# A graph-transformer layer on one core: the prologue of its software pipeline written as one list of steps per engine

## The chip, the core and the metric

The kernel runs on one core of a Trainium2 chip. The core has five engines with queues of their own: TensorE (matmul, and transposes as matmuls with an identity), VectorE, ScalarE, GpSimd and SyncE (which here only issues transfers). Each works through its own instructions in order; between engines there are only semaphores. The metric is the device time of one execution in microseconds, as the median of several runs.

## What is computed

64 graphs of 128 nodes with 256 features go through one layer of attention with 8 heads of 32 features and a mask and bias from the adjacency, then through an MLP of 1024 hidden features:

```python
nx = _ln(x, ln1_g, ln1_b)
q = (nx @ wq + bq); k = (nx @ wk + bk); v = (nx @ wv + bv)   # split into 8 heads
bias = where(adj > 0, 0.1 * adj * adj, -inf)
attn = softmax(q @ k.T / sqrt(32) + bias)
x1 = x + ((attn @ v) @ wo + bo)
n2 = _ln(x1, ln2_g, ln2_b)
out = x1 + gelu(n2 @ w1 + b1) @ w2 + b2
```

All of it is float32, and the matrix products keep that precision in a special way (below).

## The kernel before

**Tiling.** A unit is two graphs: two tiles of 128 rows, 256 rows. There are 32 units. Each product with a weight matrix is made as three fp32r matmuls: the operands are split into a high part (a cast) and a low part (the rest), and low·high, high·low and high·high are summed (`split_product`, L154, and `split_product_rows`, L159). So each activation that is multiplied by a weight has a cast on ScalarE (for the hidden layer on VectorE) and a subtraction on VectorE behind it. The weights are split once: `weight_high` and `weight_high_plain` on ScalarE, `weight_low` (L699, which also multiplies by the layer norm's gain) and `weight_low_plain` (L588) on VectorE. Biases that stand behind a layer norm are products of its shift with the raw weights: `bias_behind` (L286) into PSUM, then `bias_column` (L711) on VectorE. The output bias needs the v bias first (matmul at L435, `bo_row` on VectorE); the hidden layer's bias is made in four quarters.

**Steps of a unit.** VectorE: `ln1_stats`, `ln1_apply` (nx), `edges` (the mask and bias tile). GpSimd: `rstd1` between the two. TensorE: `nx_transpose` into bank 1 of `step`, ScalarE `nxT_high`, VectorE `nxT_low`, TensorE `project_qk` for k (bank 1) and q (bank 0) and `project_v` (into bank 0 of `att`), ScalarE `k_out` and `q_out`, VectorE `v_out`. Then `scores` into the four banks of `att`, VectorE `score_max` in four parts, ScalarE `softmax` in four parts, VectorE `sums_inverse`, GpSimd `scale_prob`, TensorE `prob_transpose` in four parts, VectorE `probT_out`, TensorE `weigh_values` into `mix`, ScalarE `oT_high`, VectorE `oT_low`, TensorE `project_out` into `mix`, VectorE `residual` and `ln2_stats`, GpSimd `rstd2`, VectorE `ln2_apply` (n2), TensorE `n2_transpose`, the split, `mlp_up` in four pieces, ScalarE GELU, VectorE `h_high` and `h_low`, TensorE `mlp_down` in four pieces, VectorE `y_out`. GpSimd also adds the output bias to the residual (`add_bo`) and b2 to x1 (`add_b2`).

**Pipeline.** Slot s handles the attention of unit s, the projections of unit s+1, the first layer norm and transposes of units s+2 and s+3, the output projection of unit s-1 and the MLP of units s-2 and s-3. One function `slot` per engine writes a slot's steps in a fixed order; `has(k)` says whether unit s+k exists. Slots -3 to 3 are written out, slots 4 to 27 run in a hardware loop of two slots a turn, the rest is written out again. What is done once (weight splits, biases) hangs in the written slots at `if s == ...`:

```python
def pipeline(eng, slot):
    for s in range(-3, FIRST):
        slot(UNIT * s, s % 2, lambda k: 0 <= s + k < NP, s)
```

In that prologue VectorE splits wq and wk in slot -2, wv in slot -1, wo at the end of slot 0, and w1 and w2 in one block near the end of slot 1, ahead of `ln2_apply(0)`; ScalarE makes the high part of w1 in slot 0 and of w2 in slot 1. `bias_column` of v stands behind `v_out(0)`.

**Loads.** SyncE issues x of units 0 and 1, the columns, the adjacency, the rows, w1 and w2 (1 MB each) and two residual tiles, then waits for `ln1_apply(0)` and loads x of unit 2; ScalarE issues wq, wk, wv and wo. In each slot SyncE waits in order for an `ln1_apply`, an `edges` and a `residual` before it loads the next x, adjacency and residual tile.

## Time and profile before

| | us |
|---|---|
| median of 3 runs | 743.91 (743.64 to 744.27) |
| the profiled execution | 742.87 |
| its span, first to last instruction | 741.1 |
| TensorE busy | 720.8 |
| VectorE busy | 605.6 |
| ScalarE busy | 487.4 |
| GpSimd busy | 281.6 |

The busy time of an engine is an average over stages with different limits. The profile also has the instructions in order of time, with the idle time of the engine before each and what ended it. Times there count from the start of the span.
### The profile page before, as it was taken

The page shows a single profiled execution, that of the slowest core. Times are in us where ns is not written, and L with a number is a line of the kernel's source. Part 1 is how long each engine was busy: PE and PEld are TensorE (multiplying, and loading weights), DVE is VectorE, ACT ScalarE, POOL GpSimd, SP SyncE. Part 2 cuts the span into 40 slices and gives each one's busy share as a digit, 9 for nine tenths or more (in the row PEclk, how much of TensorE's full clock was granted, in tenths as well). Part 3 has the DMA queues.
Part 4 walks back from the last instruction along what each step waited for, and adds up shares of the span by engine and source line. Part 5 has one row for each costly group of instructions (what it writes and reads, how often), then busy time and mean ns, then how long its engine had stood idle before and what let it go on. Part 6 is the DMA issues. An engine that isn't in the chain of part 4 may idle for free.

```text
span 741.1 us, 22059 instructions
## 1 busy us (share of the span) xinstructions
PE 720.8 (97%) x7484; PEld 703.5 (95%) x7484; DVE 605.6 (82%) x2160; ACT 487.4 (66%) x1574; POOL 281.6 (38%) x328
## 2 busy tenths in 40 slices
PE   6879999999999999999999999999999999999998
PEld 6768999999999999999999999999999999999998
DVE  4898879878788887879888788987879888877874
ACT  3656777656676765777766577765667676667731
POOL 1364422344432344432334442334443234443420
PEclk9999999999999999999999999999999999999999
DMA  8011111111110011111101111011111001111000
GB/s 284 24 37 37 52 48 27 29 49 50 50 50 21 28 50 50 50 50 28 42 28 50 50 50 36 30 34 50 50 50 50 21 28 51 37 37 30 16 16 30
DMA packets 37539, 33.23 MB, mean 45 GB/s; under 512 B 2304, under 2 KB 37120, under 8 KB 37504
## 3 DMA queue, kind: packets, MB, share of 16 engines
q1 hardware_dynamic: 36416, 31.74, 14.2%
q10 hardware_dynamic: 1088, 1.05, 0.4%
q8 instruction: 19, 0.31, 0.2%
q14 instruction: 16, 0.13, 0.1%
HBM read 24.39 MB, written 8.39 MB: 44 GB/s over the span
## 4 chain that ended last, share of the span: by engine, by line
PE 92%; DVE 3%; DMA 1%; issue 1%; ACT 1%; SPq 1%; POOL 0%; DVEq 0%; ACTq 0%; POOLq 0%
PE step L154 29%; PE mlp L159 25%; PE att L329 7%; PE mix L154 6%; PE mix L159 6%; PE att L159 5%; PE att L320 5%; PE mix L340 4%; PE step L356 3%; PE step L294 2%; DMA x_in<-in_x_dram 1%; DVE sneg L639 1%; ACT prob L534 1%; SPq L186 0%; DVE probT L650 0%
## 5 line engine op out<-in xcount | busy, mean ns | idle before, releaser
L259 POOL TENSOR_TENSOR prob<-prob,rinv 128x512 f32<-128x512 f32 x128 | 130.5, 1041 | 400.7 <-DVE rinv L646 400.7
L534 ACT ACTIVATE prob<-sneg,mneg 128x128 f32<-128x128 f32 x512 | 198.4, 391 | 4.1 <-DVE mneg L639 2.6
L159 PE MATMUL mlp<-w_lo,h_hi 128*128 128x256 f32 x512 | 147.0, 287 | 0.0
L159 PE MATMUL mlp<-w_hi,h_hi 128*128 128x256 f32 x512 | 144.8, 283 | 0.0
L159 PE MATMUL mlp<-w_hi,h_lo 128*128 128x256 f32 x512 | 144.7, 283 | 0.0
L526 ACT ACTIVATE h<-step,bias_col 128x256 f32<-128x256 f32 x192 | 79.0, 472 | 86.5 <-DVE h_lo L588 43.5
L639 DVE CUSTOM_DVE_ANT_0 sneg<-att,edge_bias 128x128 f32<-128x128 f32 x512 | 114.6, 284 | 0.8 <-issue 0.8
L154 PE MATMUL step<-n2T_hi,w_lo 128*128 128x256 f32 x384 | 111.0, 289 | 1.5 <-ACT qT L512 1.5
L588 DVE TENSOR_TENSOR h_lo<-h,h_hi 128x512 fp32r<-128x512 f32 x128 | 98.6, 771 | 15.2 <-DVE h_hi L683 3.2
L154 PE MATMUL step<-n2T_hi,w_hi 128*128 128x256 f32 x384 | 108.5, 283 | 0.0
L154 PE MATMUL step<-n2T_lo,w_hi 128*128 128x256 f32 x384 | 108.3, 282 | 0.0
L159 PEld LDWEIGHTS mlp<-w_lo,h_hi 128*128 128x128 f32 x512 | 98.0, 191 | 0.0
L159 PEld LDWEIGHTS mlp<-w_hi,h_lo 128*128 128x128 f32 x512 | 97.8, 191 | 0.0
L159 PEld LDWEIGHTS mlp<-w_hi,h_hi 128*128 128x128 f32 x512 | 97.8, 191 | 0.0
L534 ACT ACTIVATION_READ_ACCUMULATOR prob<-sneg,mneg 128x1 f32 x512 | 97.0, 190 | 0.0
L650 DVE COPY probT<-att 128x512 f32<-128x512 f32 x128 | 79.4, 679 | 21.3 <-PE att L329 21.1
L683 DVE CAST h_hi<-h 128x512 fp32r<-128x512 f32 x128 | 61.8, 483 | 37.7 <-ACT h L526 37.7
L154 PEld LDWEIGHTS step<-n2T_hi,w_lo 128*128 128x128 f32 x384 | 73.4, 191 | 1.7 <-issue 1.7
L154 PEld LDWEIGHTS step<-n2T_lo,w_hi 128*128 128x128 f32 x384 | 73.5, 191 | 0.0
L154 PEld LDWEIGHTS step<-n2T_hi,w_hi 128*128 128x128 f32 x384 | 73.4, 191 | 0.0
L503 ACT CAST nxT_hi<-step 128x512 fp32r<-128x512 f32 x32 | 18.8, 586 | 80.4 <-PE step L294 80.4
L526 ACT ACT_TABLE_LOAD x30 | 38.5, 1283 | 40.8 <-PE step L154 40.5
(105 smaller groups left out, 1908.8 us busy)
## 6 DMA issues: line engine op xcount, KB each, us to landing
x_in<-in_x_dram SPq DMA_DIRECT2D x32, 256.0 KB, 2.7
x_res<-in_x_dram SPq DMA_DIRECT2D x32, 256.0 KB, 2.7
out_dram<-y SPq DMA_DIRECT2D x32, 256.0 KB, 2.2
adj_in<-in_adj_dram SPq DMA_DIRECT2D x32, 128.0 KB, 2.5
w_raw<-in_L_gnn_w_dram SPq DMA_DIRECT2D x2, 1024.0 KB, 10.8
wq_raw<-in_L_gnn_wq_dram ACTq DMA_DIRECT2D x1, 256.0 KB, 3.9
wk_raw<-in_L_gnn_wk_dram ACTq DMA_DIRECT2D x1, 256.0 KB, 4.2
wv_raw<-in_L_gnn_wv_dram ACTq DMA_DIRECT2D x1, 256.0 KB, 5.2
```

The source lines that it names most:

```text
L154: mm = nc.tensor.matmul(psum, l[:, k, n_from:n_to], r, start=first and t == 0, stop=last and t == 2)
L159: mm = nc.tensor.matmul(psum, l, r[:, k, :], start=first and t == 0, stop=last and t == 2, skip_group_check=skip)
L259: pool.tensor_tensor(prob[:, j, heads, :], prob[:, j, heads, :], rinv[:, j, heads].unsqueeze(2).to_broadcast([P, 4, P]), ALU.mult).then_in ...
L320: mm = nc.tensor.matmul(att[:, hh % HC, c0:c0 + P], qT[r0:r0 + HD, hh // HC, j * P:(j + 1) * P], kT[r0:r0 + HD, hh // HC, j * P:(j + 1) * ...
L329: mm = nc.tensor.transpose(att[:, 2 * j + half, i * P:(i + 1) * P], prob[:, j, 4 * half + i, :], ident[:, :])
L340: mm = nc.tensor.matmul(mix[p0:p0 + HD, c0:c0 + P], v[par][:, j, hh * HD:(hh + 1) * HD], probT[:, j, hh, :], start=True, stop=True, tile_p ...
L526: act.activation(h[:, cc % 2, i, :], bank[:, i * T:(i + 1) * T], ACT.Gelu, bias=bias_col[:, 3 * DC + c:3 * DC + c + 1]).then_inc(a_h, 1)
L534: e = act.activation(prob[:, j, hh, :], sneg[:, j, hh, :], ACT.Exp, bias=mneg[:, j, hh:hh + 1], scale=-1.0, accum_out=lsum[:, j, hh:hh + 1])
L588: return dve.tensor_tensor(out_, full, high.bitcast(F32), ALU.subtract)
L639: i = dve.tensor_tensor_reduce(out=sneg[:, j, hh, :], in0=att[:, hh % HC, c0:c0 + P], in1=edge_bias[:, j, :], scale=-1.0, scalar=3e38, op0 ...
L650: dve.tensor_copy(probT[:, j, 4 * half:4 * half + 4, :], att[:, 2 * j + half, :].rearrange("p (h q) -> p h q", h=4)).then_inc(d_probT, QUA ...
L683: dve.tensor_copy(h_hi[:, 2 * cc:2 * cc + 2, :], h[:, cc % 2, :, :]).then_inc(d_hhi, 2)
```

## The change

The loop and the tail stay as they are. For TensorE, ScalarE, VectorE and GpSimd the slots -3 to 3 are replaced by a function `prologue` that lists the steps one by one; SyncE keeps its order. The helpers are the same, with three differences: `weight_low` and `weight_high` take a range of rows, so that w1 is split in two pieces and w2 in two halves; `project_v` and `v_out` are told their bank, and v of unit 0 goes to `mix` instead of `att`; and the bias columns of q, k and v have semaphores of their own (`d_bq`, `d_bk`, `d_bv`). TensorE begins with 16 transposes of the identity into `att` that nobody reads. The diff, cut to its core:

```diff
         def pipeline(eng, slot):
-            for s in range(-3, FIRST):
-                slot(UNIT * s, s % 2, lambda k: 0 <= s + k < NP, s)
...
-            def project_v(g):
+            def project_v(g, bank):
...
+            def prologue():
+
+                pe.wait_ge(p_ident, 1)
+                for _ in range(16):
+                    nc.tensor.transpose(att[:, 0, 0:P], ident[:, :], ident[:, :])
...
+                project_v(0, mix)
+                pe.wait_ge(a_qk, 4)
+                nx_transpose(1 * UNIT)
+                scores(0)
+                pe.wait_ge(dma_w["wo"], 16)
+                pe.wait_ge(d_bv, 1)
+                bias_out()
+                project_qk(1 * UNIT, "wk", 1)
+                pe.wait_ge(d_score, 8)
+                project_v(1 * UNIT, att[:, 0, :])
+                project_qk(1 * UNIT, "wq", 0)
...
+                project_out(1 * UNIT)
+                pe.wait_ge(d_wlo, 7)
+                pe.wait_ge(a_qk, 32)
+                mlp_up(0, 0, step[:, 0, :])
+                mlp_up(0, 1, step[:, 1, :])
+                pe.wait_ge(d_v, 32)
+                prob_transpose(2 * UNIT, 0, 0)
+                prob_transpose(2 * UNIT, 0, 1)
+                mlp_up(0, 2, mix)
+                pe.wait_ge(a_h, 2)
+                mlp_up(0, 3, step[:, 0, :])
...
-            def weight_high(n, gain):
+            def weight_high(n, gain, k0, k1):
 
                 act.wait_ge(dma_w[n], 16)
-                for k in range(DC):
+                for k in range(k0, k1):
...
+                nxT_high(2 * UNIT)
+                weight_high_plain("w2", 0, FC // 2)
+                act.wait_ge(s_score, 16)
+                k_out(2 * UNIT)
+                softmax(1 * UNIT, 0)
+                oT_high(0)
...
+                q_out(2 * UNIT)
+                weight_high("w1", 2, 1, 2)
+                nxT_high(3 * UNIT)
+                weight_high("w1", 2, 0, 1)
+                n2T_high(0)
...
+                softmax(2 * UNIT, 3)
+                weight_high_plain("w2", FC // 2, FC)
+                gelu(0, 0, step[:, 0, :])
...
-            def v_out(g, par):
+            def v_out(g, par, bank):
...
+            def prologue():
+                dve.wait_ge(dma_cols, 16)
+                ln1_stats(0, 0)
+                weight_low("wq", 1, 0, 0, DC)
+                ln1_apply(0, 0)
...
+                edges(0)
+                ln1_stats(2 * UNIT, 0)
+                nxT_low(1 * UNIT)
+                score_max(0, 0)
+                bias_column(2, mlp[:, 0:DC], d_bv)
+                score_max(0, 1)
...
+                ln1_apply(2 * UNIT, 0)
+                sums_inverse(0, 0)
+                v_out(0, 0, mix)
+                ln1_stats(3 * UNIT, 1)
+                v_out(1 * UNIT, 1, att[:, 0, :])
+                edges(1 * UNIT)
+                sums_inverse(0, 1)
...
+                probT_out(0, 1, 1)
+                ln1_apply(3 * UNIT, 1)
+                weight_low_plain("w2", 5, 0, FC // 2)
+                score_max(1 * UNIT, 0)
...
+                ln2_apply(0)
+                nxT_low(3 * UNIT)
+                hidden_bias()
+                score_max(2 * UNIT, 0)
...
+                oT_low(1 * UNIT)
+                weight_low("w1", 7, 2, 0, 1)
+                weight_low("w1", 6, 2, 1, 2)
+                ln1_apply(4 * UNIT, 0)
```

The order of instructions at three places follows. In these rows an instruction of VectorE named ISA is a part of `score_max`, and "waits" names the semaphores ahead of it.

TensorE, from the bias product of v to the first projection of unit 1, before:

```order
L286 MATMUL mlp<-cols_in,wv_raw 128x1 [waits d_bcol,dma_wv]
L286 MATMUL mlp<-cols_in,wv_raw 128x1 x3
L294 MATMUL step<-ident,nx 128x128 [waits d_nx,a_qk]
L294 MATMUL step<-ident,nx 128x128 x3
L320 MATMUL att<-kT,qT 128x128 [waits a_qk,d_v]
L320 MATMUL att<-kT,qT 128x128 x15
L154 MATMUL step<-nxT_hi,wk_lo 128x256
```

and now, from the transposes of unit 1:

```order
L323 MATMUL step<-ident,nx 128x128 [waits d_nx,a_qk]
L323 MATMUL step<-ident,nx 128x128 x3
L349 MATMUL att<-kT,qT 128x128 [waits a_qk]
L349 MATMUL att<-kT,qT 128x128 x15
L409 MATMUL mlp<-wo_raw,bias_col 128x256 [waits d_bv,dma_wo]
L409 MATMUL mlp<-wo_raw,bias_col 128x256
L155 MATMUL step<-nxT_hi,wk_lo 128x256
```

The scores of unit 0 no longer wait for v, and the product with the v bias, which stood behind all projections of unit 1, now stands ahead of them with its wait for `d_bv`.

VectorE, from the edge tile of unit 0 to the first score maxima, before:

```order
L627 SCALAR_TENSOR_TENSOR edge_bias<-adj_m,adj_e 128x256
L593 BN_STATS st<-x_in 128x6 x2
L598 BN_AGGR mv<-st 128x2 x2
L618 COPY v<-att 128x512
L711 TENSOR_TENSOR bias_col<-mlp,cols_in 128x2
L588 TENSOR_TENSOR nxT_lo<-step,nxT_hi 128x512
L639 ISA sneg,mneg<-att,edge_bias 128x128
```

and now:

```order
L778 SCALAR_TENSOR_TENSOR edge_bias<-adj_m,adj_e 128x256
L744 BN_STATS st<-x_in 128x6 x2
L749 BN_AGGR mv<-st 128x2 x2
L739 TENSOR_TENSOR nxT_lo<-step,nxT_hi 128x512
L790 ISA sneg,mneg<-att,edge_bias 128x128
...
L790 ISA mneg 128x1
L862 TENSOR_TENSOR bias_col<-mlp,cols_in 128x2
L790 ISA sneg,mneg<-att,edge_bias 128x128
```

The copy of v has gone behind the maxima, and the v bias column behind the first four of them; the statistics of unit 2 still stand ahead.

VectorE, from the copies of unit 1's probabilities on, before:

```order
L650 COPY probT<-att 128x512 x4
L699 SCALAR_TENSOR_TENSOR w_lo<-w_raw,cols_in,w_hi 128x1024 x2
L588 TENSOR_TENSOR w_lo<-w_raw,w_hi 128x2048
L678 TENSOR_SCALAR n<-x,mv,rs 128x256 x2
L588 TENSOR_TENSOR nxT_lo<-step,nxT_hi 128x512
```

and now:

```order
L801 COPY probT<-att 128x512 x4
L829 TENSOR_SCALAR n<-x,mv,rs 128x256 x2
L739 TENSOR_TENSOR nxT_lo<-step,nxT_hi 128x512
L875 TENSOR_TENSOR bias_col<-mlp,cols_in 128x8
...
L739 TENSOR_TENSOR oT_lo<-mix,oT_hi 128x512
L850 SCALAR_TENSOR_TENSOR w_lo<-w_raw,cols_in,w_hi 128x1024 x2
L755 TENSOR_SCALAR nx<-x_in,mv,rs 128x256 x2
```

The low part of w1 moved from ahead of n2 of unit 0 to behind the maxima of unit 2, and w2 is no longer next to it: its halves stand ahead of the maxima of unit 1 and behind the first `h_high`.

## Rows read from the trace of the kernel before

**Rows 1.** The page, part 1: busy time, share of the span and instructions of each engine.
```profile
PE 720.8 (97%) x7484; PEld 703.5 (95%) x7484; DVE 605.6 (82%) x2160; ACT 487.4 (66%) x1574; POOL 281.6 (38%) x328
```

**Rows 2.** Busy time by stretch: start:end, length, busy (x instructions) per engine, clock, DMA share.
```profile
0.00:63.14 63.14, 46.34 (x441) 42.71 (x441) 48.04 (x192) 36.79 (x130) 23.83 (x33) 0.97 0.34 107
63.14:94.00 30.86, 30.86 (x307) 30.41 (x308) 24.77 (x80) 19.50 (x58) 15.40 (x18) 1.00 0.13 41
54.00:55.00 1.00, 1.00 (x7) 1.00 (x6) 1.00 (x10) 0.21 (x1) 0.00 (x0) 0.50 0.00 0
```

**Rows 3.** Timeline of TensorE: start, length, line, what, and the idle time before it.
```profile
19.77 1.17 PE L320 MATMUL att<-kT,qT 32*128 32x128 f32 x32 [0.91 <-DVE v L618]
...
24.69 0.39 PE L159 MATMUL att<-wv_lo,nxT_hi 128*128 128x256 f32 x1 [0.70 <-DVE mneg L639]
...
26.23 1.03 PE L435 MATMUL mlp<-wo_raw,bias_col 128*128 128x256 f32 x4
...
32.79 1.17 PE L320 MATMUL att<-kT,qT 32*128 32x128 f32 x32 [0.75 <-DVE probT L650]
...
53.59 1.11 PE L356 MATMUL step<-ident,n 128*128 128x128 f32 x4 [2.71 <-DVE n L678]
...
63.14 0.36 PE L154 MATMUL step<-n2T_hi,w_lo 128*128 128x256 f32 x1 [1.55 <-ACT qT L512]
```

**Rows 4.** Timeline of VectorE from the third x tile on to the first softmax pass.
```profile
18.00 0.75 DVE L593 BATCH_NORM_STATS2 st<-x_in 128x6 f32<-128x256 f32 x2 [4.50 <-DMA x_in<-in_x_dram]
...
19.06 0.66 DVE L618 COPY v<-att 128x512 f32<-128x512 f32 x1
...
21.17 0.29 DVE L639 CUSTOM_DVE_ANT_0 sneg<-att,edge_bias 128x128 f32<-128x128 f32 x1 [0.79 <-issue]
...
24.55 0.73 DVE L604 TENSOR_SCALAR nx<-x_in,mv,rs 128x256 f32<-128x256 f32 x2
...
27.40 0.66 DVE L618 COPY v<-att 128x512 f32<-128x512 f32 x1
...
28.51 0.20 DVE L646 RECIPROCAL rinv<-lsum 128x8 f32<-128x8 f32 x1
```

**Rows 5.** Timeline of VectorE over slot 1 and into slot 2.
```profile
34.20 0.68 DVE L588 TENSOR_TENSOR nxT_lo<-step,nxT_hi 128x512 fp32r<-128x512 f32 x1
34.80 0.28 DVE L639 CUSTOM_DVE_ANT_0 sneg<-att,edge_bias 128x128 f32<-128x128 f32 x1
...
38.77 0.73 DVE L604 TENSOR_SCALAR nx<-x_in,mv,rs 128x256 f32<-128x256 f32 x2
39.42 0.29 DVE L623 TENSOR_SCALAR adj_m<-adj_in 128x256 f32<-128x256 int32 x1
...
43.98 2.69 DVE L650 COPY probT<-att 128x512 f32<-128x512 f32 x4
46.59 4.09 DVE L699 SCALAR_TENSOR_TENSOR w_lo<-w_raw,cols_in,w_hi 128x1024 fp32r<-128x1024 f32 x2
50.60 2.28 DVE L588 TENSOR_TENSOR w_lo<-w_raw,w_hi 128x2048 fp32r<-128x2048 f32 x1
52.81 0.72 DVE L678 TENSOR_SCALAR n<-x,mv,rs 128x256 f32<-128x256 f32 x2
...
58.70 0.73 DVE L604 TENSOR_SCALAR nx<-x_in,mv,rs 128x256 f32<-128x256 f32 x2
```

**Rows 6.** One line's instructions, L699: duration ns min/median/max, first and last start us.
```profile
L699 DVE SCALAR_TENSOR_TENSOR wq_lo<-wq_raw,cols_in,wq_hi x2: 481/481/481, 7.3 to 7.7; 128x256 fp32r<-128x256 f32 x2
...
L699 DVE SCALAR_TENSOR_TENSOR w_lo<-w_raw,cols_in,w_hi x2: 1872/2083/2294, 46.6 to 48.4; 128x1024 fp32r<-128x1024 f32 x2
```

**Rows 7.** Timeline of GpSimd, two products of the softmax and a normalisation beside weight splits.
```profile
28.86 2.04 POOL L259 TENSOR_TENSOR prob<-prob,rinv 128x512 f32<-128x512 f32 x2 [0.21 <-DVE rinv L646]
...
47.34 2.26 POOL L252 TENSOR_TENSOR x_b<-x,rows_in 128x512 f32<-128x512 f32 x1
...
50.88 2.69 POOL L236 TENSOR_TENSOR rs<-ve,mhalf 128x2 f32<-128x2 f32 x1
```

More of the change, by code:

```diff
@@ L199, in _, with slot @@
             load_x_res(UNIT, 1)
-            def slot(g, par, has, s):
+            def slot(g, par, has):
                 if has(4) and has(2):
@@ L217, in slot @@
                     sp.dma_start(rows(outs, g - 3 * UNIT), y[1 - par][:, :, :]).then_inc(dma_out[1 - par], 16)
+            for s in range(-2, FIRST):
+                slot(UNIT * s, s % 2, lambda k: s + k >= 0)
             pipeline(sp, slot)
@@ L260, in scale_prob, with slot @@
                                        rinv[:, j, heads].unsqueeze(2).to_broadcast([P, 4, P]), ALU.mult).then_inc(p_prob, QUARTER)
-            def slot(g, par, has, s):
+            def slot(g, par, has):
                 before = g - UNIT
@@ L276, in slot @@
                     rstd1(g + 3 * UNIT)
+            def prologue():
+                rstd1(0)
+                rstd1(1 * UNIT)
+                rstd1(2 * UNIT)
+                scale_prob(0, 0)
+                rstd1(3 * UNIT)
+                scale_prob(0, 1)
+                pool.wait_ge(d_bo, 1)
+                add_bo(0, 0)
+                scale_prob(1 * UNIT, 0)
+                scale_prob(1 * UNIT, 1)
+                rstd2(0)
+                rstd1(4 * UNIT)
+                add_b2(0, 0)
+                add_bo(1 * UNIT, 1)
+                add_bo(2 * UNIT, 0)
+                scale_prob(2 * UNIT, 0)
+                scale_prob(2 * UNIT, 1)
+                rstd1(5 * UNIT)
+                rstd2(1 * UNIT)
+                add_bo(3 * UNIT, 1)
+                add_b2(1 * UNIT, 1)
+                scale_prob(3 * UNIT, 0)
+                scale_prob(3 * UNIT, 1)
+                rstd1(6 * UNIT)
+                add_b2(2 * UNIT, 0)
+                rstd2(2 * UNIT)
+            prologue()
             pipeline(pool, slot)
@@ L376, in mlp_down, with bias_out, slot @@
                 mm.then_inc(s_down, 2)
+            def bias_out():
+                for k in range(DC):
+                    mm = nc.tensor.matmul(mlp[:, 0:D], bias_col[:, 2 * DC + k:2 * DC + k + 1].to_broadcast([P, P]),
+                                          raw["wo"][:, k, :], start=(k == 0), stop=(k == DC - 1))
+                mm.then_inc(s_bo, 1)
             def bias_quarter(i):
                 bias_behind(mlp[:, 0:FC], "w1", 3, i * FC // 4, (i + 1) * FC // 4).then_inc(s_b1, 1)
-            def slot(g, par, has, s):
+            def slot(g, par, has):
                 before, ahead, two_ago, three_ago = g - UNIT, g + UNIT, g - 2 * UNIT, g - 3 * UNIT
-                if s == -1:
-                    pe.wait_ge(dma_w["wk"], 16)
-                    bias_behind(mix[:, 0:DC], "wk", 1, 0, DC).then_inc(s_bcol, 1)
-                if s == 0:
-                    pe.wait_ge(d_v, UNIT)
                 if has(0):
@@ L482, in _ @@
+            prologue()
             pipeline(pe, slot)
@@ L540, in oT_high, with slot @@
                 act.copy(oT_hi[:, :, :, :], mix[:, :].rearrange("p (j c q) -> p j c q", j=GG, c=DC)).then_inc(a_oThi, UNIT)
-            act.wait_ge(dma_cols, 16)
-            def slot(g, par, has, s):
+            def slot(g, par, has):
                 before, ahead, two_ago, three_ago = g - UNIT, g + UNIT, g - 2 * UNIT, g - 3 * UNIT
@@ L583, in _ @@
+            prologue()
             pipeline(act, slot)
@@ L694, in y_out, with weight_low @@
                                   ALU.add).then_inc(d_y, UNIT)
-            def weight_low(n, nth, gain):
+            def weight_low(n, nth, gain, k0, k1):
                 dve.wait_ge(a_whi, nth)
-                for k in range(DC):
+                for k in range(k0, k1):
                     i = dve.scalar_tensor_tensor(out=lo[n][:, k, :], in0=raw[n][:, k, :],
@@ L711, in bias_column, with scale_bq, row_bo, hidden_bias @@
                 dve.tensor_tensor(bias_col[:, c0:c0 + DC], psum, cols_in[:, 4 * DC + c0:5 * DC + c0],
-                                  ALU.add).then_inc(d_bcol, 1)
-            def slot(g, par, has, s):
+                                  ALU.add).then_inc(semaphore, 1)
+            def scale_bq():
+                dve.wait_ge(d_bq, 1)
+                dve.tensor_scalar(bq_scaled[:, :], bias_col[:, 0:DC], SCALE, None, ALU.mult).then_inc(d_bq, 1)
+            def row_bo():
+                dve.wait_ge(s_bo, 1)
+                dve.tensor_tensor(bo_row[:, :], mlp[:, 0:D], rows_in[:, 0:D], ALU.add).then_inc(d_bo, 1)
+            def hidden_bias():
+                dve.wait_ge(s_b1, 4)
+                dve.tensor_tensor(bias_col[:, 3 * DC:], mlp[:, 0:FC], cols_in[:, 7 * DC:], ALU.add).then_inc(d_b1, 1)
+            def slot(g, par, has):
                 before, ahead, two_ago, three_ago = g - UNIT, g + UNIT, g - 2 * UNIT, g - 3 * UNIT
@@ L792, in _ @@
+            prologue()
             pipeline(dve, slot)
```

307 lines of the change are left out of this document (221 added, 86 removed).

## The prediction

> **What bounds the kernel now.** I read the busy shares first: TensorE is busy for 720.8 of 741.1 us [rows 1], so about 20 us of the span are open to any edit that leaves the matrix work alone. Then the busy time by stretch: in the first 63.14 us TensorE is busy 46.34 us, and from there to 94 us it has no idle time at all [rows 2]; the loop and the tail aren't touched. So the change can move only one thing: the moment at which TensorE reaches the first piece of the up projection of unit 0. Before, that is 63.14 us [rows 3]. By then the same work has been issued in both orders: the projections of units 0 to 3, scores 0 to 2, both halves of attention of units 0 and 1, the output projections 0 and 1, all bias products. What follows is dense in the old kernel. The gain is therefore 63.14 us less the new time of that instruction, less any idle time that the new order leaves after it.
>
> Of the 16.8 us idle before 63.14, 4.9 are the first loads. The rest is some twelve gaps of 0.3 to 2.7 us. The longest sits before the transposes of n2, which wait for VectorE while it makes the low parts of w1 and w2 in one block of 6.2 us [rows 3]; the next, 1.55 us, waits for qT at 63.14. TensorE also ran at half speed around the first one: granted clock 0.50 from 54 to 55 us, that is 1.2 instead of 2.4 GHz [rows 2].
>
> **The early part: nothing is won before the third x tile lands.** VectorE stands idle for 4.50 us until 18.00, waiting for x of unit 2 [rows 4]. Its load is issued after the first normalised tile, behind 2 MB of w1 and w2, in both kernels. The new order puts the first layer norm of unit 0 behind the small columns (about 0.6 us later) and w_q's low half ahead of it; all of that ends by about 14 us and then VectorE stands at the same load, ln1_stats of unit 2, with nxT_low(1) and the first score maxima queued behind it. I take 18.00 for it again. The same holds for the sixteen identity transposes and for v of unit 0 in the mix bank: they bring TensorE through scores(0) at about 16 us instead of 20.9, but the score maxima can't start before VectorE is free. Worth of this part: nothing on TensorE's side, and 1.5 us on VectorE's, since v_out no longer stands between (score maxima at 19.66 instead of 21.17 [rows 4]).
>
> The new order adds a wait here: bias_out of TensorE needs the v bias column, and VectorE makes that behind its first four maxima. Queued behind it on TensorE are all projections of unit 1. TensorE thus idles from about 16 to 20.65 us, 4.7 us. A pause of 2.71 us left the clock at half [rows 2, 3]; this one is longer, so I expect about 3 us at half clock behind it (before, it was back at full some 2.9 us after 53.59). That costs about 1.5 us on TensorE.
>
> The Trainium skill, TensorE: Matmul & The Clock Gate, "What's actually happening", says that the array is throttled when idle and that activity releases it. That speaks for the transposes as a warm-up and against the pause behind scores(0), which would undo them. By the rule the warm-up lets the first projections run at full clock, and the pause puts the next ones back to half; the sum below counts no gain from the one, and for the other goes by the rows above.
>
> **The ledger of VectorE.** From 18.00 on VectorE is the engine that nearly always has work, and the up projection needs its last weight split. I add its work in the new order up to the end of w1's low half, each cost being the start of one row to the start of the next.
>
> First stretch: ln1_stats(2) 19.06-18.00 = 1.06; nxT_low(1) 34.80-34.20 = 0.60; the maxima of unit 0, 24.55-21.17 = 3.38, and a bias column 0.1. Then the set that stood from 24.55 to 28.51 (ln1_apply, edges, an inverse, ln1_stats, v_out, bo_row): 3.96. One more v_out and inverse, 0.8. Four copies of probT, 46.59-43.98 = 2.61, with some waiting in it. nxT_low(2) 0.60, ln1_apply(3) 39.42-38.77 = 0.65, and the first half of w2: half of 52.81-50.60, 1.10. Sum 14.86 [rows 4, 5].
>
> Second stretch, from the maxima of unit 1 through its copies: 46.59-34.80 = 11.79, less the ln1_apply that now stands earlier, 0.65: 11.14 [rows 5].
>
> Third: ln2_apply(0), nxT_low(3), the b1 column, the maxima of unit 2, oT_low(1), n2T_low(0), the same set as from 52.81 to 58.70: 5.89 [rows 5].
>
> Fourth: the low half of w1. It took 46.59 to 50.60, 4.0 us. The trace prices it from two sides. The pieces of w_q with 256 columns took 0.481 us, and halves of other weights go at one column in about 1.04 ns (w2's 2048 in 2.28 us against 512 in 0.68), which makes 1.28 us of 1024 columns, 2.5 us for the two. The measured ones took 1.87 and 2.29 [rows 5, 6], while GpSimd made x1 + b2, itself 2.26 us long; beside w2's low half its small power op took 2.69 us [rows 7]. In the new order GpSimd has done its adds by about 50 us and then waits for the inverse of unit 2, which VectorE makes behind w1. So I take 2.5, and keep 4.0 for the range.
>
> The Trainium skill, SBUF, "Who interferes with whom", says a VectorE instruction with two inputs in SBUF and a GpSimd instruction that reads SBUF exclude each other. The trace agrees with its sign in the 2.26 and 2.69 us above; by that rule alone the split costs its undisturbed time whenever GpSimd is idle, which is the lower end.
>
> Sum of work: 14.86 + 11.14 + 5.89 + 2.5 = 34.4, so 52.4 us if VectorE never waited. **Its waits.** v_out(1) needs project_v(1). TensorE restarts at 20.65; bias_out takes 1.03, the key projection and project_v some 1.4 each (project_v's start at 24.69 and the next at 26.23 [rows 3] hold it). At full clock that ends at 24.6, at half clock throughout at 28.4; with 3 us at half clock, at 26.2. VectorE is there at 25.5: wait 0.9. The copies and nxT_low(2) around the second product of unit 0 (GpSimd's two halves take 2.04 us [rows 7], so probabilities are ready at about 30.45): 0.3. residual(0) behind project_out(0), and the inverse and last copy of unit 1 behind ScalarE's softmax: 0.4. Maxima of unit 2 behind scores(2): 0.1. Together 1.7.
>
> 52.4 + 1.7 = 54.1, and 0.05 until TensorE starts: **54.15 us**. TensorE's own line is close behind: it would finish project_out(1) at about 53.6, so a VectorE faster than this ledger buys little. Gain: 63.14 - 54.15 = 9.0 us. Scores come at about 32.5 (before 32.79 [rows 3]) and 45.4 us, the n2 transposes at about 46.6 instead of 53.59: most of the gain arises there, as the weight pieces no longer stand ahead of ln2_apply.
>
> **After it.** From 54 us on I find each operand of TensorE ready: the second half of w2 is needed by the down projection's third piece only; GELU's table load sits after the softmax of unit 2 at about 57 us, and the first h at 59 is wanted at 59. That is the tightest place. x_res of unit 3 now loads behind edges(3), at about 67 us, and holds up GpSimd's add_bo(3) and add_b2(1) until about 72; residual(2), which needs them, comes at about 76. I cost this at nothing; if one of these covers is gone, it is 0.5 to 2 us.
>
> The profiled execution took 742.87 us for a span of 741.1; it would become 742.87 - 9.0 = 733.9. The median stands 1.0 above it: 743.91 - 9.0 = **734.9 us**.
>
> **The rivals.** (1) Handoffs: several waits of a hand-written order come out longer, or w1 stays at 4.0. Each wait lands on VectorE's line in full. w1 alone gives 736.4, with 2 us of waits behind it 738.5. For it speaks that this line has under 2 us of slack; against it, that the costs are measured ones. Chance 0.25. (2) A shorter line: x lands earlier, or the clock holds so that v_out(1) never waits. Then TensorE's own line decides, some 0.5 to 2.5 us better: 732.4 to 734.4. Chance 0.13. (3) Off the path: the loop starts with an engine so far behind that the gain is idled away by slot 5, leaving 742.5 to 744. For it: VectorE is busy 24.77 of 30.86 us after the prologue [rows 2], so backlog drains slowly; against it: that is still a fifth of slack, and the tail of its list isn't longer. Chance 0.04. (4) Slower: the pause behind scores(0) drops the clock, and the short waits after it keep it at half. TensorE has some 31 us of work from 20.65 to the up projection; at half rate that is 31 us more, less some 2 us of waits that this swallows, which puts it at about 83 instead of 63.14 and the whole near 764. The point of decision: 9 us are eaten when 18 us of work run at half rate. Against it: gaps of up to 1.55 us left the clock at full in the old run, and it came back within 3 us of dense work. Chance 0.03.
>
> **How the numbers follow.** Forecast 734.9 with chance 0.55, its own range 733.4 to 736.4. With rival 1 up to 738.5 and rival 2 down to 732.4, the range is 732.2 to 738.6; outside it lie rivals 3 and 4 and the far ends of 1 and 2. A measurement of this kernel can tell 0.2%, 1.5 us. Faster 0.93, within 0.04, slower 0.03.
>
> **What would show it.** First x-bound stop of VectorE ending at 18.0; first maxima at 19.7; TensorE idle from 16 to 20.7 ahead of bias_out, with half-rate matmuls behind; second scores at 32.5, third at 45.4; n2 transposes near 46.6; w1's two low pieces at 1.25 us each with GpSimd idle; up projection at 54.2; no idle TensorE after that. A third tile landing late, or waits over 1 us in TensorE's list after 21 us, would make it wrong.

## The result, and the profile after

| | before | after |
|---|---|---|
| median, us | 743.77 (742.34 to 744.27, 4 runs) | 733.82 (732.75 to 736.67, 4 runs) |
| the profiled execution | 742.87 | 732.75 |
| its span | 741.1 | 731.0 |
| start of the up projection | 63.14 | 53.05 |

The ratio is 0.9868, with a 95% interval of 0.9848 to 0.9889. The medians differ by 9.95 us and the profiled executions by 10.12 us. In the profile the span became 10.1 us shorter and the up projection starts 10.09 us earlier; from it to the last instruction there are 678.0 us in both kernels.

The page of the changed kernel, part 1 (it answers to rows 1):

```profile
PE 722.6 (99%) x7500; PEld 706.1 (97%) x7500; DVE 602.9 (82%) x2161; ACT 487.9 (67%) x1575; POOL 279.5 (38%) x328
```

Busy time by stretch, columns as in rows 2. The third stretch is VectorE's line from the third x tile to the end of w1's low half:

```profile
0.00:53.05 53.05, 48.13 (x456) 45.30 (x457) 41.81 (x179) 34.08 (x121) 20.22 (x32) 1.00 0.38 120
53.05:94.00 40.95, 40.95 (x440) 40.05 (x439) 37.45 (x139) 31.59 (x105) 16.72 (x19) 1.00 0.14 41
17.39:52.87 35.48, 32.20 (x373) 29.58 (x372) 33.29 (x153) 27.33 (x106) 16.77 (x20) 1.00 0.11 35
```

Ahead of the up projection TensorE is idle for 4.9 us instead of 16.8, and behind it not at all. VectorE is busy 33.29 of 35.48 us.

The timeline of TensorE (answers to rows 3):

```profile
1.61 3.68 PE L480 MATMUL att<-ident 128*128 128x128 f32 x16 [1.61 <-POOL ident L231]
5.08 1.71 PE L315 MATMUL mlp<-cols_in,wq_raw 128*128 128x1 f32 x8
...
13.92 0.41 PE L155 MATMUL step<-nxT_lo,wq_hi 128*128 128x256 f32 x1
14.13 0.41 PE L155 MATMUL step<-nxT_hi,wq_hi 128*128 128x256 f32 x1
...
14.68 0.28 PE L155 MATMUL step<-nxT_hi,wq_hi 128*128 128x256 f32 x1
14.80 0.28 PE L155 MATMUL step<-nxT_hi,wq_lo 128*128 128x256 f32 x1
...
17.47 1.17 PE L349 MATMUL att<-kT,qT 32*128 32x128 f32 x32
20.18 1.10 PE L409 MATMUL mlp<-wo_raw,bias_col 128*128 128x256 f32 x4 [1.54 <-DVE bias_col L862]
...
31.12 1.17 PE L349 MATMUL att<-kT,qT 32*128 32x128 f32 x32
...
44.52 1.17 PE L349 MATMUL att<-kT,qT 32*128 32x128 f32 x32 [0.16 <-DVE probT L801]
45.62 0.66 PE L385 MATMUL step<-ident,n 128*128 128x128 f32 x4
...
52.93 0.28 PE L160 MATMUL mix<-wo_hi,oT_hi 128*128 128x256 f32 x1
53.05 0.34 PE L155 MATMUL step<-n2T_hi,w_lo 128*128 128x256 f32 x1
```

The gain builds up by stage: the scores of unit 1 come 1.67 us earlier than before, the transposes of n2 7.97 us, the up projection 10.09 us [rows 3]. At 13.92 to 14.13 the matmuls step by 0.21 us, at 14.68 to 14.80 by 0.12 us: the array ran at 1.2 GHz until 14.35 and at 2.4 after it. The pause before `bias_out` is 1.54 us, and the transposes of n2 have no wait ahead of them where 2.71 us stood [rows 3]. The window row of 11 to 14 us:

```profile
11.00:14.00 3.00, 3.00 (x14) 3.00 (x15) 2.26 (x8) 0.44 (x1) 1.63 (x2) 1.00 1.08 368
```

The granted clock reads 1.00 in it although the steps are those of half clock. So ahead of a record's first change I go by the steps.

The timeline of VectorE (answers to rows 4 and 5):

```profile
17.39 0.75 DVE L744 BATCH_NORM_STATS2 st<-x_in 128x6 f32<-128x256 f32 x2 [1.65 <-DMA x_in<-in_x_dram]
...
19.04 0.28 DVE L790 CUSTOM_DVE_ANT_0 sneg<-att,edge_bias 128x128 f32<-128x128 f32 x1
...
24.89 0.25 DVE L749 BATCH_NORM_AGGREGATE mv<-st 128x2 f32<-128x6 f32 x2 [0.15 <-DVE st L744]
25.06 0.66 DVE L769 COPY v<-att 128x512 f32<-128x512 f32 x1
...
31.15 1.22 DVE L739 TENSOR_TENSOR w_lo<-w_raw,w_hi 128x1024 fp32r<-128x1024 f32 x1
32.50 0.29 DVE L790 CUSTOM_DVE_ANT_0 sneg<-att,edge_bias 128x128 f32<-128x128 f32 x1
...
44.29 0.73 DVE L829 TENSOR_SCALAR n<-x,mv,rs 128x256 f32<-128x256 f32 x2
...
50.48 2.47 DVE L850 SCALAR_TENSOR_TENSOR w_lo<-w_raw,cols_in,w_hi 128x1024 fp32r<-128x1024 f32 x2
52.87 0.73 DVE L755 TENSOR_SCALAR nx<-x_in,mv,rs 128x256 f32<-128x256 f32 x2
```

The v of unit 1 is copied at 25.06 with no wait, n2 is made at 44.29 instead of 52.81 [rows 5], and the two pieces of w1 take 2.39 us from start to start. One line's instructions (answers to rows 6), then GpSimd beside it (answers to rows 7):

```profile
L850 DVE SCALAR_TENSOR_TENSOR w_lo<-w_raw,cols_in,w_hi x2: 1275/1276/1278, 50.5 to 51.7; 128x1024 fp32r<-128x1024 f32 x2
```

```profile
46.11 2.54 POOL L248 TENSOR_TENSOR x_res<-x_res,bo_row 128x512 f32<-128x512 f32 x2
53.85 4.04 POOL L261 TENSOR_TENSOR prob<-prob,rinv 128x512 f32<-128x512 f32 x4 [5.21 <-DVE rinv L797]
```

GpSimd stood idle for 5.21 us while w1 was split, and each piece took 1.28 us instead of 1.87 and 2.29 [rows 6].

The chain of work that ended last, from the scores of unit 2 on (start, length, engine, tile and line):

```profile
44.52 1.17 PE att L349 x32
...
46.28 1.43 PE step L155 x12
...
51.79 1.42 PE mix L160 x12
```

In this stretch it is TensorE's own work, one piece behind the other, up to the up projection. VectorE's last piece of w1 is ready only just before TensorE gets there, by 0.1 to 0.2 us (52.87 to 52.95 against 53.05).

### The profile page after: what moved, and what is told of

Read it like the earlier page. It is cut to its first block, busy times and chain, and to the rows that moved or that the text cites. A ratio compares the mean times of both kernels' runs of the same rounds, so it can differ in the third digit from the quotient of the medians.

```text
span 731.0 us, 22087 instructions
## 1 busy us (share of the span) xinstructions
PE 722.6 (99%) x7500; PEld 706.1 (97%) x7500; DVE 602.9 (82%) x2161; ACT 487.9 (67%) x1575; POOL 279.5 (38%) x328
## 4 chain that ended last, share of the span: by engine, by line
PE 94%; DVE 2%; DMA 1%; SPq 1%; issue 1%; POOL 0%; DVEq 0%; POOLq 0%
PE step L155 30%; PE mlp L160 25%; PE att L358 7%; PE mix L155 6%; PE mix L160 6%; PE att L160 6%; PE att L349 5%; PE mix L369 4%; PE step L385 3%; PE step L323 2%; DMA x_in<-in_x_dram 1%; DVE sneg L790 1%; SPq L186 1%; POOL prob L261 0%; DVE v L769 0%
## 5 line engine op out<-in xcount | busy, mean ns | idle before, releaser
L834 DVE CAST h_hi<-h 128x512 fp32r<-128x512 f32 x128 | 60.0, 470 | 35.8 <-ACT h L635 35.8
## 6 DMA issues: line engine op xcount, KB each, us to landing
w_raw<-in_L_gnn_w_dram SPq DMA_DIRECT2D x2, 1024.0 KB, 10.1
```

What stands on the lines that cost most here:

```text
L834: dve.tensor_copy(h_hi[:, 2 * cc:2 * cc + 2, :], h[:, cc % 2, :, :]).then_inc(d_hhi, 2)
```

## The experiments

My theory was the prediction's: the path runs through VectorE, the gain comes from where the weight splits stand, and the sixteen transposes are worth nothing. Rivals: the transposes bring the gain (through the clock), ScalarE's new order does, or v in the mix bank. Two kinds of runs tell them apart: the new kernel with one part undone, and the old one with one part added. All tables give the median, the ratio to the old kernel on the same chip with its interval, and of the profiled execution the span and the starts of the statistics of unit 2, the first score maximum and the up projection (us).

### The start of the pipeline

Without the transposes:

```diff
-                for _ in range(16):
-                    nc.tensor.transpose(att[:, 0, 0:P], ident[:, :], ident[:, :])
```

> The changed kernel without the sixteen identity transposes. In the changed kernel the matmuls still start one every 0.213 us from 10.98 to 14.35 us and one every 0.118 only behind that, so the transposes did not lift the clock. Theory (they buy nothing): the bias product of wq starts at about 4.7 instead of 5.08, the first projection at about 10.9, scores of unit 0 end before 19, the up projection of unit 0 starts at 53.0 +- 0.3, time within 0.5 us of the changed kernel's 733.8. Rival (they bring the lift forward): the clock rises later, near 15.4 as in the kernel before, scores end near 19.6, the first maxima start 0.8 us later, time 734.6 or more.

With as many fp32r matmuls of 256 columns on ones in their place:

```diff
-                    nc.tensor.transpose(att[:, 0, 0:P], ident[:, :], ident[:, :])
+                    nc.tensor.matmul(att[:, 0, 0:T], warm[:, 0:P], warm[:, :], start=True, stop=True)
```

> The changed kernel with the sixteen transposes replaced by sixteen fp32r matmuls of 256 columns on a tile filled with ones (their result is not read). Theory (what the clock answers to is dense matmuls with wide operands, not a busy queue): the clock is at full from about 5 us, the bias products of wq, wk and wv take about 0.9 us each instead of 1.7, the first projection starts at 9.9 to 10.3 and its matmuls come every 0.118 us, scores of unit 0 end at about 16.5 to 17, but VectorE is still held by the third x tile until 17.4 to 18.0, so the up projection starts at 53.0 +- 0.3 and the time stays at 733.8 +- 0.7; TensorE idles about 3 us ahead of bias_out and the clock falls to half there. Rival 1 (the clock falls back during the bias products): pace 0.213 again at 11. Rival 2 (TensorE's early line counts): time 1 to 2 us lower.

With v of unit 0 in `att` again, so that the scores wait for its copy:

```diff
-                project_v(0, mix)
+                project_v(0, att[:, 0, :])
...
+                pe.wait_ge(d_v, 8)
                 scores(0)
...
                 ln1_stats(2 * UNIT, 0)
+                v_out(0, 0, att[:, 0, :])
                 nxT_low(1 * UNIT)
...
-                v_out(0, 0, mix)
```

> The changed kernel with v of unit 0 back in the att bank, so that scores of unit 0 wait for v_out(0), which VectorE makes right behind the statistics of unit 2. Theory: VectorE's line from the landing of the third x tile to the first maxima is 0.6 us of v_out and about 1.2 us of waiting for TensorE longer, less the 0.6 us that v_out no longer takes later: the first maxima start about 3.0 us behind the landing instead of 1.7, and the time is 735.0. TensorE's pause there is over 2 us, and if the clock falls with it, up to 1 us more. Rival (no effect, since the ledger's waits take it in): 733.8.

And the changed kernel a second time:

> The changed kernel once more, on the chip of the next three, so that they can be compared. Theory (the landing of the third x tile, behind w2, moves the whole run, and what moves it is not the kernel): single times spread over 2 us or more and median 733.5 to 735; the span less the landing is 713.6 to 714.5. Rival: spread of a few tenths.

| | median | ratio | span | unit 2 | first maximum | up projection |
|---|---|---|---|---|---|---|
| changed kernel | 733.82 | 0.9848 to 0.9889 | 731.0 | 17.39 | 19.04 | 53.05 |
| again | 734.0 | 0.9862 to 0.9892 | 730.8 | 17.14 | 18.82 | 52.85 |
| no transposes | 734.45 | 0.9852 to 0.9896 | 731.7 | 17.79 | 19.80 | 53.80 |
| dense warm-up | 734.53 | 0.9845 to 0.9893 | 733.3 | 18.93 | 20.58 | 55.34 |
| v in att | 737.24 | 0.9891 to 0.9937 | 735.7 | 18.81 | 21.97 | 57.75 |

The transposes are worth nothing that these runs can tell: 734.45 against 733.82 and 734.0. The profile does show a small effect. Without them the projections of unit 0 kept the steps of 0.21 us until 16.69 instead of 14.35, and the first maximum stands 2.01 us behind the landing of the third x tile instead of 1.65:

```profile
16.69 0.33 PE L160 MATMUL mix<-wv_lo,nxT_hi 128*128 128x256 f32 x1
```

This is one execution of each, and whether the transposes did that stays open. In four of the five, span less first maximum is 711.9 to 712.7: whatever moves the first maximum moves the end with it. Without a wait for v the maximum stands 1.65 to 2.0 us behind the landing, which came between 17.1 and 18.9 us in these five, though all issue the same loads. That could make about half of the 3.9 us between single executions of the changed kernel (732.75 to 736.67); only one of them has a profile, so this isn't shown.

The dense warm-up did raise the clock, and lost it again. Its window rows on both sides of 8.5 us:

```profile
8.20:8.50 0.30, 0.30 (x3) 0.30 (x4) 0.27 (x3) 0.00 (x0) 0.00 (x0) 1.00 0.79 150
8.50:8.75 0.25, 0.25 (x4) 0.25 (x3) 0.25 (x2) 0.00 (x0) 0.00 (x0) 0.63 0.98 246
9.00:14.00 5.00, 4.97 (x23) 4.89 (x24) 4.36 (x13) 2.54 (x6) 1.03 (x2) 0.50 1.05 381
```

Bias products, whose moving operand has one column, and 1.21 us idle lay between. So the first projections ran at half clock in all of these kernels, and the rival that I had named for this run came true. Nor did it keep to 53.0 and 733.8: x landed at 18.93, TensorE idled 2.99 us ahead of `bias_out`, and its clock was at half from 22.2 to 25.6 us:

```profile
21.72 1.56 PE L412 MATMUL mlp<-wo_raw,bias_col 128*128 128x256 f32 x4 [2.99 <-DVE bias_col L866]
```

Scores(0) ended at 18.73, nearly as in the changed kernel (18.64). So the late third tile alone made the pause long enough for the half clock that I had predicted for the changed kernel.

The v in its own bank is worth 3.3 us (737.24 against 733.9, the middle of the two runs of the changed kernel), more than the 1.5 us of one copy and more than I had expected (735.0, and up to 1 us more with the clock). The profile agrees once the late landing is taken out: from landing to last instruction there are 716.9 us, in the changed kernel 713.6. TensorE and VectorE with v in `att`:

```profile
20.59 1.17 PE L349 MATMUL att<-kT,qT 32*128 32x128 f32 x32 [2.96 <-DVE v L770]
23.12 2.04 PE L409 MATMUL mlp<-wo_raw,bias_col 128*128 128x256 f32 x4 [1.36 <-DVE bias_col L863]
```

```profile
29.73 0.69 DVE L770 COPY v<-att 128x512 f32<-128x512 f32 x1 [2.28 <-PE att L160]
```

Two pauses, 2.96 and 1.36 us, and the clock is down: `bias_out` takes 2.04 us instead of 1.10, and the copy of v(1) waits 2.28 us for its projection. That, too, is the tail that I had predicted for the changed kernel itself; the two pauses together are nearly as long as the 4.7 us that I had assumed.

### The weight splits and ScalarE's order

All low parts of w1 and w2 in one block ahead of `ln2_apply(0)`, the rest as changed (w2's second high half moves up too):

```diff
                 probT_out(1 * UNIT, 1, 1)
+                weight_low_plain("w2", 5, 0, FC // 2)
+                weight_low("w1", 7, 2, 0, 1)
+                weight_low("w1", 6, 2, 1, 2)
+                weight_low_plain("w2", 8, FC // 2, FC)
                 ln2_apply(0)
```

> The changed kernel with all low parts of w1 and w2 put back in one block ahead of ln2_apply of unit 0 (and the second high half of w2 on ScalarE ahead of it). Theory (the place of the splits is what the gain hangs on): TensorE idles 4 to 5 us ahead of the n2 transposes and its clock falls to half there, w1's low halves take about 2 us each beside GpSimd's adds, the up projection starts at 57.5 to 58.5, time 738.3 to 739.5. Rival (the gain comes from the other moves; VectorE's total work is nearly the same): up projection at about 54.2, time 735.

The old kernel with only its two splits moved, w1 ahead of `ln1_apply` of slot 2, w2 ahead of the first `h_high`:

```diff
-                if s == 1:
-                    weight_low("w1", 5, 2)
-                    weight_low_plain("w2", 6, 0, FC)
...
+                if s == 2:
+                    weight_low("w1", 5, 2)
```

> The kernel before with one part of the change alone: the low part of w1 moved behind the score maxima of unit 2 and that of w2 ahead of the first h_high, nothing else. Theory: the n2 transposes follow the bias products at about 51 instead of 53.6, the clock stays at full, and the up projection starts at about 57.5 instead of 63.14, behind ScalarE's softmax of unit 2 and k_out, q_out; time 738.2, 5.6 us of the 10. Rival A (splits are all of it): 734. Rival B (splits are only the one visible gap): 2.7 us, 741.

The same, and ScalarE's `k_out` and `q_out` of unit 3 between the quarters of the softmax of unit 2:

```diff
+                if s == 2:
+                    softmax(g, 0)
+                    k_out(ahead)
+                    softmax(g, 1)
+                    q_out(ahead)
+                    softmax(g, 2)
+                    softmax(g, 3)
```

> b_split (the kernel before with the low parts of w1 and w2 moved) plus one more part of the change: in slot 2 ScalarE makes k_out and q_out of unit 3 between the quarters of unit 2's softmax instead of behind it. In b_split TensorE stood 2.37 us ahead of the up projection waiting for qT, with VectorE's splits done 2.9 us earlier. Theory: that wait goes, and with it the fall of the clock that followed; the up projection starts 2.4 us earlier relative to the landing of the third x tile, about 1 us more at full clock behind it: 739.2 to 740. Rival (the splits already set the end and qT only hides it): 742 as b_split.

The changed kernel with that interleaving undone:

```diff
-                k_out(3 * UNIT)
                 oT_high(1 * UNIT)
                 softmax(2 * UNIT, 1)
-                q_out(3 * UNIT)
                 softmax(2 * UNIT, 2)
                 softmax(2 * UNIT, 3)
+                k_out(3 * UNIT)
+                q_out(3 * UNIT)
```

> The changed kernel with that one part undone: ScalarE makes k_out and q_out of unit 3 behind the whole softmax of unit 2. Theory: qT comes at about 55.2 instead of 51.9, TensorE idles some 2.2 us ahead of the up projection (one step from 53.05 to 55.3), time 736.0 to 737. Rival (later slack takes it in): 734.

| | median | ratio | span | first maximum | up projection |
|---|---|---|---|---|---|
| changed, splits in a block | 743.47 | 0.9983 to 1.0012 | 740.7 | 20.16 | 62.86 |
| old, splits moved | 742.52 | 0.9966 to 0.9990 | 741.7 | 22.39 | 62.41 |
| old, splits moved, ScalarE interleaved | 740.52 | 0.9947 to 0.9973 | 740.1 | 23.36 | 59.48 |
| changed, softmax first | 737.84 | 0.9903 to 0.9949 | 735.1 | 19.29 | 55.87 |

The block takes the whole gain away, 4 to 5 us more than I expected of it. Its VectorE, its GpSimd, its TensorE and the window behind:

```profile
45.42 1.22 DVE L739 TENSOR_TENSOR w_lo<-w_raw,w_hi 128x1024 fp32r<-128x1024 f32 x1
46.55 4.49 DVE L850 SCALAR_TENSOR_TENSOR w_lo<-w_raw,cols_in,w_hi 128x1024 fp32r<-128x1024 f32 x2
50.96 2.28 DVE L739 TENSOR_TENSOR w_lo<-w_raw,w_hi 128x1024 fp32r<-128x1024 f32 x1
```

```profile
47.72 4.44 POOL L248 TENSOR_TENSOR x_res<-x_res,bo_row 128x512 f32<-128x512 f32 x2
```

```profile
53.94 1.11 PE L385 MATMUL step<-ident,n 128*128 128x128 f32 x4 [7.12 <-DVE n L829]
```

```profile
52.00:56.00 4.00, 2.06 (x10) 2.06 (x11) 4.00 (x20) 0.85 (x3) 0.16 (x1) 0.50 0.00 0
```

Three costs add up. One half of w2 takes 1.22 us at 45.42, when GpSimd mostly does small things, and the other, of equal size, 2.28 us at 50.96, for half of that time beside GpSimd's adds; w1's pieces take 4.49 us for 2.55, and the two adds 4.44 us for 2.54. TensorE idles for 7.12 us, and then works at half clock.

Moving the splits in the old kernel buys only 0.8 us where I had expected 5.6. The up projection then waits for something else:

```profile
62.41 0.55 PE L154 MATMUL step<-n2T_hi,w_lo 128*128 128x256 f32 x1 [2.37 <-ACT qT L512]
```

ScalarE made qT of unit 3 behind all of softmax(2). The profiled execution, the slowest of ten, also had two stretches at half clock in it that the old kernel's has not: from 21.0 to 24.4 us behind a pause of 2.27 us, and from 31.2 to 34.6 us:

```profile
31.50:34.00 2.50, 2.50 (x14) 2.50 (x13) 2.07 (x4) 0.00 (x0) 2.36 (x4) 0.50 0.00 0
```

With ScalarE interleaved the wait for qT is gone and the up projection starts 2.9 us earlier, but two new waits stand behind it:

```profile
63.28 0.39 PE L154 MATMUL mix<-n2T_hi,w_lo 128*128 128x256 f32 x1 [0.77 <-DVE x L668]
...
67.62 0.65 PE L329 MATMUL att<-ident,prob 128*128 128x128 f32 x4 [1.33 <-POOL prob L259]
```

They are 2.1 us, and the span is only 1.6 us shorter than with the splits alone; by the medians the kernel is 2.5 us under the old one's 743.04 beside it. The reverse shows the same wait in the changed kernel:

```profile
55.87 0.55 PE L155 MATMUL step<-n2T_hi,w_lo 128*128 128x256 f32 x1 [2.43 <-ACT qT L621]
56.22 0.41 PE L155 MATMUL step<-n2T_lo,w_hi 128*128 128x256 f32 x1
```

2.43 us idle and then half clock (0.41 long, steps of 0.21), together 3.8 us; I had expected 2.2 to 3.2. So, against 733.9, the parts cost 9.6 (splits), 3.9 (ScalarE) and 3.3 us (v) when each is undone alone, 16.8 for a gain of 9.9; added to the old kernel the splits bring 0.8 us and the splits with ScalarE's part 2.5. The landing of the third x tile isn't what makes these differences. From the first maximum, which stands behind the landing, to the last instruction there are 719.9 us in the old kernel, 719.3 with its splits moved and 716.7 with ScalarE's part too; and 712.0 in the changed one, 715.8 with softmax first and 720.5 with the block. They are waits in a row on one path, and a part pays in full only once the next wait is gone too. Which of the other moves bring the rest when added to the old kernel was not run.

### Beyond the change

The rest asks what bounds the prologue now. First: no transposes, the bias product of v behind scores(0), and x of unit 2 loaded between w1 and w2:

```diff
-            for n, w in (("w1", w1), ("w2", w2)):
...
+            sp.wait_ge(d_nx, UNIT)
+            sp.sem_inc(sp_alone, 1)
+            load_x(2 * UNIT, 0)
+            sp.dma_start(raw["w2"][:, :, :], w2.rearrange("(k p) n -> p k n", p=P)).then_inc(dma_w["w2"], 16)
```

> The changed kernel with three more moves: no identity transposes; the bias product of wv behind the scores of unit 0 instead of ahead of its projections; x of unit 2 loaded ahead of w2. Theory (VectorE's stretch from the third x tile on is what sets the end): its statistics of unit 2 no longer wait, the first maxima are bound by TensorE's scores at about 18.1 to 18.6, each run alike whatever the landing of w2, the clock stays at full since the pause behind the scores is filled; up projection at 52.3 to 52.8, time 732.3 to 733.2. Rival (moving the load only trades waits): 733.8, or later if w2 lands too late for its high part at 28.

This with w2's low halves late (behind the first `h_high` and behind n2's second low part), so that 1.1 us leave VectorE's line:

```diff
-                weight_low_plain("w2", 5, 0, FC // 2)
```

> a_best with the low half of w2 off VectorE's line ahead of the up projection: its first half behind the first h_high, its second ahead of h_low(0, 2). Theory (VectorE's work up to the end of w1's low half is the bound): 1.1 us less work, but TensorE's own line and qT take over about 0.8 us earlier, so the up projection starts at 52.2 to 52.6 instead of 53.05, less up to 0.4 us of a new wait ahead of mlp_down(0, 0): 731.7 to 732.5. Rival (TensorE's own line already sets it): 732.5 or later.

The first with dense matmuls on ones in three groups of 16, 8 and 10, around the bias products and behind the first transposes:

```diff
+                warm_up(8)
                 pe.wait_ge(p_ident, 1)
                 nx_transpose(0)
+                warm_up(10)
```

> a_best (no transposes, wv's bias product behind the scores, x of unit 2 ahead of w2) with dense matmuls of 256 columns on a tile of ones in three groups: 16 at the start, 8 behind the bias product of wk, 10 behind the transposes of unit 0. Theory (dense work lifts the clock by 6 us, and what let it fall in a_dense_warm were the bias products and the pause after them): with the gaps filled the first projections run at full clock, scores of unit 0 end about 1 to 1.5 us earlier, and since VectorE no longer waits for x there, the maxima and the end do too: 731.2 to 731.9 against 732.5 of a_best. Rival: the clock falls during the bias products anyway and the added matmuls delay the projections: 733 to 734.

And both together:

> Both of these together. If VectorE's line from the first maxima on is the bound, the two gains add: 730.5 to 731.5. If one takes the other's place, the better of the two.

| | median | ratio | span | unit 2 | first maximum | up projection |
|---|---|---|---|---|---|---|
| early load | 732.52 (732.34 to 732.77) | 0.9829 to 0.9874 | 731.0 | 14.98 | 19.07 | 53.06 |
| and w2 late | 733.42 | 0.9853 to 0.9884 | 730.9 | 15.01 | 18.66 | 52.65 |
| and warm | 731.52 | 0.9829 to 0.9865 | 729.7 | 15.33 | 17.80 | 51.81 |
| both | 731.48 (730.52 to 731.67) | 0.9828 to 0.9855 | 728.7 | 14.86 | 16.52 | 50.51 |

With the early load the tile is there by 14.98, and the first maximum still comes at 19.07. VectorE with the early load:

```profile
14.98 0.74 DVE L745 BATCH_NORM_STATS2 st<-x_in 128x6 f32<-128x256 f32 x2
...
18.46 0.69 DVE L740 TENSOR_TENSOR nxT_lo<-step,nxT_hi 128x512 fp32r<-128x512 f32 x1 [2.33 <-ACT nxT_hi L613]
```

It now waits for TensorE, which reaches the transposes of unit 1 at 17.08 because its first projections run at half clock. What the load seems to gain is evenness: four times within 0.43 us, where the changed kernel spread over 3.9 and 1.9 (with w2 late they spread over 1.0). With both limits gone (TensorE reaches the first projections at full clock) the maximum comes at 16.52 and the up projection at 50.51. TensorE of the last version:

```profile
10.17 0.39 PE L157 MATMUL step<-nxT_hi,wk_lo 128*128 128x256 f32 x1 [0.34 <-DVE nxT_lo L751]
17.66 1.10 PE L415 MATMUL mlp<-wo_raw,bias_col 128*128 128x256 f32 x4 [0.44 <-DVE bias_col L874]
```

It ran beside the second run of the changed kernel on the same chip and is 2.5 us below it (731.48 against 734.0); its slowest time, 731.67, is under the other's fastest, 732.57. So it beats both kernels. Its profiled execution is the fastest of five, and the clock need not hold in the others: in the profiled one of the kernel above it, with the same warm-up, it fell at about 9 us and was back by 12.

w2 late gave nothing, where I had expected 731.7 to 732.5: from first maximum to up projection there are 33.99 us with the half on VectorE's line and 33.99 without it. VectorE where the half used to be:

```profile
32.12 0.29 DVE L791 CUSTOM_DVE_ANT_0 sneg<-att,edge_bias 128x128 f32<-128x128 f32 x1 [1.27 <-issue]
```

It idles for 1.27 us until the scores of unit 1 are there: the half had lain under that wait.

## Why the prediction held, and where its steps missed

**The frame.** Only the start of the up projection moves, and nothing behind it gives the gain back: shown. 678.0 us follow it in both kernels, and TensorE has no idle time from 53.05 to 94 us. I had 54.15 us and 734.9 us; measured were 53.05 and 733.82. The late x_res of unit 3 did hold GpSimd up for 8.33 us until 69.30, and cost nothing, as I had put it. The handoffs (rival 1) stayed small, and neither the loop (rival 3) nor the clock (rival 4) took anything.

**What came is rival 2's picture.** I had given it 0.13: x lands earlier or the clock holds, `v_out(1)` never waits, and then TensorE's own line decides, at 732.4 to 734.4. In the profiled execution x landed earlier, the clock held, `v_out(1)` did not wait, and the chain ran on TensorE alone from 44.52 on. The time, 733.82, lies in the overlap of that range with the forecast's own, so the number alone can't tell the two apart. I had put VectorE's line 0.5 us behind TensorE's (54.1 against 53.6); measured, it ended 0.1 to 0.2 us ahead.

**Where the 1.1 us between lie.** Cut VectorE's line at the same places:

| stretch | predicted, waits included | measured |
|---|---|---|
| landing of the third x tile | 18.00 | 17.39 |
| to the maxima of unit 1 | 16.06 | 15.11 |
| to `ln2_apply(0)` | 11.54 | 11.79 |
| to the low half of w1 | 5.99 | 6.19 |
| low half of w1 | 2.5 | 2.39 |

They sum to 1.2 us, of which TensorE gives back 0.1: its own line ends level with VectorE's, `project_out(1)` running right up to 53.05. Two terms make most of it: the landing, 0.61 us, and the first stretch, 0.95 us. The landing varies by itself, between 17.1 and 18.9 us in the five kernels of the first table; that it was early here is chance. The 0.95 is the step that failed.

**The pause of TensorE ahead of `bias_out` was sized wrong.** I took scores(0) to end at about 16 us, the wait as 4.7 us, and from that 3 us of half clock and a wait of 0.9 us for v(1). Scores(0) ended at 18.64, the wait was 1.54 us, the clock stayed up and v(1) was never waited for. The error sits ahead of it: I let the first projections run at full clock on the strength of the transposes, and they ran at half until 14.35. That is 1.6 of the 2.6 us: in the last version, at full clock, they and scores(0) took 6.06 us from 10.17 on, and from 10.98 that would have ended at 17.04. What the other 1.0 us is stays open. The mechanism exists all the same, as the dense warm-up and the run with v in `att` show, with pauses of 2.99 us and of 2.96 and 1.36 us. By the Trainium skill, TensorE: Matmul & The Clock Gate, "What's actually happening", activity releases the throttle; in this trace the transposes and the bias products, from 1.61 us on, had not released it at 13.9 us, while in the second run of the same kernel the clock was up at 5.1 us and down again before the projections.

**The early part** was put at nothing for the transposes, which the medians bear out, and rightly at 1.5 us for v's bank as far as the first maximum goes (1.65 us from landing to maximum, against 3.17). But the bank was worth more: the run with v in `att` lost 3.3 us, since there the pauses drop the clock. I had looked at the two effects apart.

**The block of splits** takes nearly the whole gain when it alone is put back (9.6 of 9.9 us), which bears out where I had placed the gain; that moving the splits alone brings 0.8 us I had not foreseen. In the changed kernel w1 took its undisturbed time. The low end of the bound was the right one because GpSimd was idle, which the block run confirms from the other side. The Trainium skill, SBUF, "Who interferes with whom", has a VectorE instruction with two SBUF inputs and a GpSimd one that reads SBUF in each other's way; the trace of the block run agrees, with 1.22 against 2.28 us for the two equal halves of w2.

**One term of the ledger wasn't on the path.** I added 1.10 us for w2's first half. Taken out, it left a wait of 1.27 us in its place. VectorE's line is a sum of work only where nothing else is late; around scores(1) TensorE's line is level with it. I had no wait for scores(1) in the sum, so it came out as long as it did only because w2's half filled that place. For the whole line I had 34.4 us of work and 1.7 of waits; measured were 33.29 and 2.19.

**A slip in rival 4.** By its own sum, in which 31 us of work at half rate cost 31 us more, 9 us are eaten by 9 us of work, which then take 18 us. The prediction says 18 us of work. Nothing else rests on it.

## What to carry to other kernels

Ask of each part of a reordering what the next wait is once its own is gone: here the splits moved alone bring 0.8 us, and cost 9.6 when they alone are put back. Put a split of two SBUF operands on VectorE where GpSimd has nothing to read. And estimate TensorE's first stretch at half clock unless a trace shows it full, because a stretch that takes longer also shortens the pause behind it. Where two engines' lines end within half a microsecond of each other, sum both.

## What the runs showed that I had not expected

- Keeping TensorE's queue full was not enough for the clock. Sixteen transposes and the bias products behind them left the projections at steps of 0.21 us until 14.35. In the second run of the same kernel the clock was up by 5.1 us (the bias products took 1.01 us instead of 1.71) and down again from 8.6.
- Pauses of up to 1.9 us behind dense work left the clock up with one exception, and those of 2.3 to 7.1 us had it down, within the pause or up to 1.3 us behind it. The exception is the old kernel with its splits moved: 1.25 us at 29.76, then one-column products, then half clock from 31.2. The old kernel itself has 1.28 us at the same place and stayed at full.
- The adds of GpSimd and the splits of VectorE slow each other by a factor of 1.7 to 1.9 (2.54 to 4.44 us, 2.55 to 4.49 us).
- A load of 256 KB issued behind 2 MB landed anywhere between 17.1 and 19.3 us in the ten profiled executions that issue it there. Issued ahead of the second MB it was there before the first maximum needed it.
